# Adding the destination row on GpSimd instead of TensorE, in six of twenty blocks of each attention head

## The diff under test

GpSimd gets a loop over the heads, in which it adds `rb2` to `r2` for blocks 1, 5 and 8 of each half into the same ring `ex`, with a semaphore `pooled` of its own. TensorE's matmuls for these blocks are gone; ScalarE reads SBUF there instead of PSUM. In the first head of a layer, blocks 1 and 5 of the first half stay lean blocks on VectorE, so that head has four such blocks instead of six. The queue that reloads `rb2` also waits for `pooled`.

```diff
@@ -44,11 +44,15 @@
 
 
 ADD_AT = [3, 7, 9]
-ADDS, TURNS = 2 * len(ADD_AT), 2 * (T - len(ADD_AT))
+POOL_AT = [1, 5, 8]
+ADDS, POOLS = 2 * len(ADD_AT), 2 * len(POOL_AT)
+TURNS = 2 * T - ADDS - POOLS
 
 
 FIRST_LEAN = [0, 1, 2, 3, 4, 5, 7, 9]
 MORE = len(FIRST_LEAN) - len(ADD_AT)
+FEWER_POOLS = sum(s in FIRST_LEAN for s in POOL_AT)
+FEWER_TURNS = MORE - FEWER_POOLS
 FIRST_BLOCK = 6
 STREAM, STREAM_TO = 3, 7
 BEHIND = 4
...
@@ -64,9 +68,19 @@
     return lean_block(h, j) or j % T in ADD_AT
 
 
+def pool_block(h, j):
+
+    return not lean_block(h, j) and j % T in POOL_AT
+
+
 def of_vector(h, j):
 
     return sum(vector_block(h, v) for v in range(j))
+
+
+def of_pool(h, j):
+
+    return sum(pool_block(h, v) for v in range(j))
 
 
 def of_lean(h, j):
...
@@ -150,8 +164,8 @@
             zp_ready=NC * T, z_ready=NC * T, ones=1, spilled=[16 * HT * spill] * 2, elt_ready=3 * told, elt_sb=3 * told, scaled=1, el_out=16 * told,
             elb_in=[16 * n for n in of_rest], r_ready=heads, rt_ready=laid, rt_sb=laid, r_out=[16 * n for n in of_dma],
             el_spread=3, r_first=1, r_spread=2, row1_sb=2, row2_sb=2,
-            rb_in=[16 * n * own for n in of_dma], relued=(2 * T * heads - len(FIRST_LEAN)) * self.batched, t_ready=(TURNS * heads - MORE) * self.batched,
-            added=(ADDS * heads + MORE) * self.batched, rb2_in=[16 * n * self.batched for n in of_rest],
+            rb_in=[16 * n * own for n in of_dma], relued=(2 * T * heads - len(FIRST_LEAN)) * self.batched, t_ready=(TURNS * heads - FEWER_TURNS) * self.batched,
+            added=(ADDS * heads + MORE) * self.batched, pooled=(POOLS * heads - FEWER_POOLS) * self.batched, rb2_in=[16 * n * self.batched for n in of_rest],
             er_in=[16 * n * self.batched for n in of], r2_in=[48 * heads * self.batched] * 2, z_in=[16 * n * spill for n in of_dma], e_ready=2 * T * heads, leaned=2 * T * heads * (not self.batched),
             p_ready=2 * T * heads, p_free=2 * heads * (not self.batched), ag_ready=banks, out_done=banks, stored=[(8 * banks - 16) * (heads > 1 and not self.batched)] * 2)
         self.since = {k: [0, 0] if isinstance(v, list) else 0 for k, v in self.totals.items()}
...
@@ -655,11 +671,13 @@
                 if not isinstance(i, int) or i > 0:
                     e.wait_ge(L.added, L.since["added"] + ADDS * (h - 1) + MORE)
                     apart(e)
+                    e.wait_ge(L.pooled, L.since["pooled"] + POOLS * (h - 1) - FEWER_POOLS)
+                    apart(e)
                 if not first:
                     e.dma_start(L.rb2[u], over(r_rows[h, T:2 * T, :].rearrange("t p -> (t p)"))).then_inc(L.rb2_in[u], 16)
                 for half in range(2):
                     if not first:
-                        e.wait_ge(L.t_ready, L.since["t_ready"] + TURNS * (h - 1) + TURNS // 2 * (half + 1) - MORE)
+                        e.wait_ge(L.t_ready, L.since["t_ready"] + TURNS * (h - 1) + TURNS // 2 * (half + 1) - FEWER_TURNS)
                         apart(e)
                     for v in range(3):
                         e.dma_start(L.r2[half][P:P + 1, v, :],
...
@@ -856,10 +874,33 @@
                         e.dma_start(by_tile(L.dst)[:, j, bass.ds(h * L.D, L.D)],
                                     L.og[j % 2][:, 0:L.D]).then_inc(L.stored[j % 2], 16)
 
+            def pool_head(h, u, i):
+                for j in range(2 * T):
+                    if not pool_block(h, j):
+                        continue
+                    half, s = j // T, j % T
+                    if isinstance(h, int) and h == 0:
+                        e.wait_ge(L.row2_sb, L.since["row2_sb"] + 2)
+                    elif j == POOL_AT[0]:
+                        e.wait_ge(L.rb2_in[u], L.since["rb2_in"][u] + 16 * (i + u))
+                    e.wait_ge(L.relued, L.since["relued"] + heads_before(h, 2 * T, 2 * T - len(FIRST_LEAN)) + j - of_lean(h, j) + 1)
+                    e.wait_ge(L.p_ready, L.since["p_ready"] + 2 * T * h + j + 1)
+                    apart(e)
+                    e.tensor_tensor(L.ex[j % 4], L.r2[half][0:P, s % 3, :], L.rb2[u][:, half * HALF:(half + 1) * HALF],
+                                    ALU.add).then_inc(L.pooled, 1)
+
             if L.spill:
                 with e.Fori(0, L.H - 1) as h:
                     store(h)
                 store(L.H - 1)
+            if L.batched:
+                pool_head(0, 0, 0)
+                pool_head(1, 1, 0)
+                with e.Fori(1, L.H // 2 - 1) as i:
+                    for u in range(2):
+                        pool_head(2 * i + u, u, i)
+                for u in range(2):
+                    pool_head(L.H - 2 + u, u, L.H // 2 - 1)
 
         def moe_gpsimd(e, M):
 
...
@@ -1172,7 +1213,7 @@
 
             def batched_head(h, u, first, last):
                 for j in range(2 * T):
-                    if not vector_block(h, j):
+                    if not vector_block(h, j) and not pool_block(h, j):
                         exponents(h, j)
                     if j >= BEHIND:
                         sum_block(h, (j - BEHIND) // T, (j - BEHIND) % T)
...
@@ -1436,8 +1477,12 @@
                 if vector_block(h, j):
                     e.wait_ge(L.added, L.since["added"] + heads_before(h, ADDS, ADDS + MORE) + of_vector(h, j) + 1)
                     src = L.ex[j % 4]
+                elif pool_block(h, j):
+                    e.wait_ge(L.pooled, L.since["pooled"] + heads_before(h, POOLS, POOLS - FEWER_POOLS) + of_pool(h, j) + 1)
+                    src = L.ex[j % 4]
                 else:
-                    e.wait_ge(L.t_ready, L.since["t_ready"] + heads_before(h, TURNS, TURNS - MORE) + j - of_vector(h, j) + 1)
+                    e.wait_ge(L.t_ready, L.since["t_ready"] + heads_before(h, TURNS, TURNS - FEWER_TURNS)
+                              + j - of_vector(h, j) - of_pool(h, j) + 1)
                     src = block_exponents(j)
                 e.wait_ge(L.p_ready, L.since["p_ready"] + 2 * T * h + j + 1)
                 apart(e)
```

More of the change, by code:

```diff
@@ L173, in __init__ @@
         self.added = signals["added"]
+        self.pooled = signals["pooled"]
         self.rb2_in = signals["rb2_in"]
@@ L322, in graph_transformer @@
             added=sem("added"),
+            pooled=sem("pooled"),
             rb2_in=[sem("rb2_in0"), sem("rb2_in1")],
```

## The program it belongs to

```python
def _gat_layer(x, W, attn_l, attn_r, bias, src, dst, num_heads, head_dim, use_elu):
    z = (x @ W).reshape(N, num_heads, head_dim)
    el = jnp.sum(z * attn_l, axis=-1)
    er = jnp.sum(z * attn_r, axis=-1)
    e = jax.nn.leaky_relu(el[src] + er[dst], NEG_SLOPE)
    m = jax.ops.segment_max(e, dst, num_segments=N)
    ex = jnp.exp(e - m[dst])
    denom = jax.ops.segment_sum(ex, dst, num_segments=N)
    alpha = ex / denom[dst]
    msg = alpha[:, :, None] * z[src]
    out = jax.ops.segment_sum(msg, dst, num_segments=N)
    ...
x = _gat_layer(node_features, W0, al0, ar0, b0, src, dst, 12, 64, True)
x = _gat_layer(x, W1, al1, ar1, b1, src, dst, 12, 64, True)
x = _gat_layer(x, W2, al2, ar2, b2, src, dst, 1, 768, False)
```

## Baseline

| what | value |
|---|---|
| time, median of 3 runs | 3276.16 us (3274.57 to 3277.33) |
| span of the profiled execution | 3280.7 us |
| PE (TensorE matmul) busy | 2891.6 us, 88% |
| PEld (weight load, overlaps PE) busy | 2149.3 us, 66% |
| DVE (VectorE) busy | 1927.6 us, 59% |
| ACT (ScalarE) busy | 1123.6 us, 34% |
| POOL (GpSimd) busy | 133.5 us, 4% |

### Its profile

The page is one execution under the profiler, slowest core; times in us unless marked ns, Lnnn a source line. Parts: engine busy times, 40 slices in busy tenths (PEclk is TensorE's granted clock), DMA queues, the critical chain, the costliest instruction groups (busy, mean ns, idle before and its releaser), DMA issues.

```text
span 3280.7 us, 45229 instructions
## 1 busy us (share of the span) xinstructions
PE 2891.6 (88%) x14595; PEld 2149.3 (66%) x14596; DVE 1927.6 (59%) x3779; ACT 1123.6 (34%) x1805; POOL 133.5 (4%) x187
## 2 busy tenths in 40 slices
PE   6877899999969999996978869979999999896994
PEld 4544688888558888854656634458888555565773
DVE  7747999995699999646542134486643234533012
ACT  1111577776237777722103311122111211201110
POOL 0000000000000000000001120000000000000113
PEclk9979799999979999998979989989999999897997
DMA  2000111111011111100125542112222210113436
GB/s 70 0 33 24 56 48 48 57 50 52 0 47 54 49 46 46 42 26 17 50 93 179 198 147 71 45 62 78 76 80 80 83 50 13 36 57 138 174 134 208
DMA packets 81797, 230.97 MB, mean 70 GB/s; under 512 B 14333, under 2 KB 27079, under 8 KB 79177
## 3 DMA queue, kind: packets, MB, share of 16 engines
q1 hardware_dynamic: 58410, 165.02, 13.8%
q0 software_dynamic: 16144, 47.16, 4.8%
q10 hardware_dynamic: 7125, 17.28, 1.5%
HBM read 177.71 MB, written 54.43 MB: 71 GB/s over the span
## 4 chain that ended last, share of the span: by engine, by line
PE 39%; DVE 6%; DMA 4%; issue 2%; ACT 1%; POOL 1%; SPq 0%; ACTq 0%; DVEq 0%; POOLq 0%
PE psum L1137 15%; PE psum L1009 10%; PE psum L1265 4%; PE psum L1274 4%; PE psum L1104 2%; DVE arena L1697 1%; PE psum L1213 1%; DMA arena<-xn_rows,arena 1%; DMA arena<-y_rows,arena 1%; POOL arena L898 1%; PE psum L1252 1%; DVE arena L1820 1%; DMA arena<-raw 0%; ACT arena L1523 0%; PE psum L1247 0%
## 5 line engine op out<-in xcount | busy, mean ns | idle before, releaser
L1009 PE MATMUL psum<-arena 128*125 128x384 f32 (+1 forms) x1776 | 642.0, 521 | 4.6 <-ACT arena L1356 4.4
L1168 PEld LDWEIGHTS psum<-arena 125*125 125x125 f32 x4800 | 585.6, 193 | 58.3 <-DVE arena L1833 7.0
L1168 PE MATMUL psum<-arena 125*125 (+1 forms) x4800 | 579.8, 274 | 5.7 <-DVE arena L1833 5.7
L1009 PEld LDWEIGHTS psum<-arena 128*125 128x125 f32 x1776 | 333.4, 190 | 286.3 <-issue 115.1
L1137 PE MATMUL psum<-arena 125*125 125x256 f32 (+3 forms) x2040 | 510.0, 411 | 4.9 <-DVE arena L1883 4.3
L1137 PEld LDWEIGHTS psum<-arena 125*125 125x125 f32 x2040 | 382.2, 188 | 122.5 <-DVE arena L1883 4.5
L1833 DVE SCALAR_TENSOR_TENSOR arena<-arena,edge_counts 125x625 f32<-125x625 f32 x480 | 382.1, 806 | 78.3 <-ACT arena L1444 78.3
L1157 PE MATMUL psum<-arena,spread 126*125 126x313 f32 (+1 forms) x1304 | 422.0, 447 | 6.8 <-DMA arena<-r_rows 6.4
L1431 ACT ACTIVATE arena<-arena,el 125x625 f32<-125x625 f32 x464 | 373.8, 806 | 1.1 <-DMA arena<-el_rows 1.1
L1764 DVE CUSTOM_DVE_ANT_0 arena<-arena,no_edge_bias 125x1250 bf16<-125x1250 f32 x250 | 363.7, 1455 | 6.1 <-DMA arena<-el_rows 3.0
L1444 ACT ACTIVATE arena<-psum,el 125x625 f32<-125x625 f32 x326 | 254.9, 782 | 210.7 <-PE psum L1157 200.3
(11 more groups left out here) (219 smaller groups left out, 2608.4 us busy)
## 6 DMA issues: line engine op xcount, KB each, us to landing
arena<-el_rows SPq DMA_DIRECT2D x49, 610.4 KB
arena<-in_L_ffn_W SPq DMA_DIRECT2D x16, 1152.0 KB, 8.8
y_rows<-arena SPq DMA_DIRECT2D x47, 384.0 KB, 2.5
arena<-r_rows SPq DMA_DIRECT2D x22, 610.4 KB
arena<-in_L_w SPq DMA_DIRECT2D x16, 768.0 KB, 6.3
raw<-arena POOLq DMA_DIRECT2D x38, 250.0 KB, 2.9
arena<-raw SPq DMA_DIRECT2D x8, 1000.0 KB
arena<-in_x SPq DMA_DIRECT2D x20, 375.0 KB
```

Of the source, the lines that this page charges most:

```text
L1009: ins = e.matmul(bank[0:P, 0:w], L.xt[u][:, k, :], L.w_sb[:, k, at:at + w], start=(k == 0), stop=(k == L.KT - 1))
L1168: ins = e.matmul(banks[2 + half][0:P, d * 65:(d + 1) * 65], Ph[half][:, s, d * P:(d + 1) * P], L.z[:, s, h, :], start=False, stop=(s == T ...
```

## A guess before measuring

TensorE was taken to bound the twelve-head layers barely, VectorE close behind; 140 GpSimd adds shutting VectorE out for 204 us, less 41 us idle and up to 41 us hidden, gave +122 on 3276: 3398 us, range 3285 to 3450.

## Timing with the edit

The kernel now needs 4.6% more time.

The kernel after takes 3429.05 us (median of 4 runs, 3405.26 to 3445.95) against 3275.6 us before: 1.0457 times as long, 95% interval 1.042 to 1.0495. The profiled execution is the fastest of the four; its span is 3403.6 us, 122.9 us more than before.

What follows compares the result with a forecast made beforehand.

Steps and rivals of the forecast that it cites:

- the relief of TensorE: Twelve-head layers: six groups of four L1157 matmuls, about 7.6 us, leave TensorE per head; at most 1.7 us a head won.
- TensorE sets the pace: Twelve-head layers: in 200 us TensorE is busy 200.0 and VectorE 190.8; a head takes 37.7 us, VectorE filling 36.0.
- shut each other out for whole instructions: Twelve-head layers: assumed that a GpSimd add and a VectorE instruction reading two SBUF tensors block each other for full length.
- The price of an addition: 140 GpSimd adds, 0.80 to 1.46 us each, shut VectorE out for 112 to 204 us; the long add favoured.
- The deductions: Off the shut-out time come 41 us of idle time and up to 41 us of VectorE work on PSUM or tiny tiles.
- The sum: Whole kernel: shut-out time less deductions leaves +30 to +163 us, put near the long add at +122.
- without hindrance: Opposite case: engines do not hinder each other, VectorE's 36.0 us bound a head, time 3235 us; faster was given 0.17.

## Looking back

### Why the kernel became slower, and where the prediction was right and wrong

The main cause: GpSimd's additions hold up VectorE's instructions that read two SBUF tensors, and VectorE's busy time grows by 1.02 us for each of the 140. Before the change TensorE bounded the heads and VectorE was nearly as busy (190.8 us of 200), so the relief of TensorE could win little, and VectorE, lengthened by 142.3 us over the two layers' heads (838.4 to 980.7 us), became the bound: a typical head took 43.4 us with VectorE busy for 42.7, in place of 37.6. The two stretches of heads grew by 120.1 us of the 122.9 us between the two profiled executions. With the 140 additions replaced by fills that only write, at the same places, the kernel took 3278.12 us in place of 3429.05; with the additions made aside into a tile that nobody reads, and TensorE's work untouched, it took 3416.4 us. The second cause, not foreseen and smaller: TensorE's granted clock fell from 0.97 to 0.76 and 0.82 in the heads.

- That TensorE sets the pace and VectorE follows closely: right. A head of the steady kind took 37.6 us with TensorE busy all of it.
- That GpSimd and VectorE, when both read SBUF and VectorE reads two tensors, shut each other out for whole instructions: right, and it carries the result. In one case read from the timeline GpSimd's addition, started during one of VectorE's, ended 1.16 us after it, and VectorE's weight instruction, started in the meantime, took 1.90 us in place of 0.80 and ended 0.66 us after GpSimd's. The Trainium skill says in "SBUF — State Buffer", section "Who interferes with whom", that a VectorE instruction with two SBUF inputs contends with a GpSimd one that reads SBUF and not with one that only writes it. The runs agree: in the three kernels with GpSimd reading, the weight instruction took 1078 to 1085 ns in the mean; with GpSimd only writing, at most 814 ns.
- The price of an addition, put between 0.80 and 1.46 us with the weight on 1.46, 204 us in all: in its bounds, but too high. The shortest addition took 1.287 us; as an estimate, 140 of that length are 180 us. The Trainium skill, "GPSIMD Engine Reference", section "Performance versus the Vector engine", gives 4497 ns for 2048 float32 columns, from which an estimate for 625 is 1.37 us; the traces' 1.29 us is near it.
- The deductions, 41 us of VectorE's idle time and 41 us hidden behind VectorE's work on PSUM or tiny tiles: also too high, and this offset the first. VectorE's busy time grew by 142 us, so of the estimated 180 us about 38 passed beside idle time or work that was not held up; its instruction that reads PSUM and writes 320 columns took 492 ns in the mean before and after. Over the two stretches VectorE's idle time (window less busy) fell by 22 us more, from 87.3 to 65.1. So the deductions came to about 60 us and not 82.
- The sum came to +122 us; the two profiled executions differ by 122.9 us, the medians by 153 us. That the first two agree so well is partly luck: two terms were off in opposite ways, and the profiled execution was the fastest of four. The sum missed part of the typical cost even though the range held the time.
- The step that failed is what the relief of TensorE brings. The forecast said that without hindrance VectorE's 36.0 us would bound a head and the time be 3235 us. With GpSimd only writing, heads at full clock did take 36.3 to 36.4 us, and the last two heads of each layer, which have no maximum to find, took 28.5 to 28.7 us in place of 34.9 to 37.5. The kernel still took 3278.12 us against 3281.82, ratio 0.997 to 1.0017, because with fewer matmuls the granted clock fell to 0.90 and 0.86 and five other heads took 39.6 to 45.8 us. The forecast counted all matmuls at full clock.
- The size of the clock's part in the change: when TensorE made the six blocks' matmuls as well, for nobody, VectorE's busy time stayed the same (981.6 against 980.7 us), the clock rose to 0.92 and 0.94, and the time fell from 3429.05 to 3393.72 us, by 35 us (37 us with each set against its own kernel before). That is the net: the last two heads of each layer were 22 us longer in all with the matmuls back. In the profiled executions, the fastest of each kernel, the net in the two stretches is only 7 us, so the clock's part differs from execution to execution. The Trainium skill says in "TensorE: Matmul & The Clock Gate", section "Part 1: The HAM clock gate", that the throttled state is the default and activity releases it; this case agrees in direction, as the kernel with more matmuls was granted the higher clock.
- What stays open: the kernel with additions aside was 23 us slower than the one in which both engines add, at equal TensorE work, and its clock was lower (0.87 and 0.92); no run tells why. The kernel after spreads wider (3405.26 to 3445.95 us) than the kernel before, and the time follows the clock: the four executions were granted 0.880, 0.872, 0.869 and 0.865 over their whole span, in the order of their times, 3405.26, 3424.74, 3433.37 and 3445.95 us. Why one is granted less than another is open too.

### What to carry to other kernels

GpSimd was no spare engine here for work that reads SBUF, as VectorE was near its limit with instructions that read two SBUF tensors. Charge what VectorE loses (1.02 us for an addition of 625 float32 columns), and compare it with VectorE doing the addition (0.69 us). A fill that only writes SBUF was free of this. Taking matmuls away also lowered TensorE's granted clock, in each of the three kernels that did it; where TensorE is the bound by a small margin, reckon with that before counting its remaining work at the upper level.

### What the runs showed of the hardware

- VectorE's custom maximum over 1250 columns is shut out as well: its longest instruction was 2773 ns in the kernel after, 1.32 us above the median of 1453 ns, the same excess as that of the longest weight instruction (2129 against 805 ns). Shortest, median and longest are in this row of the kernel after:

```profile
L1809 DVE CUSTOM_DVE_ANT_0 arena<-arena,no_edge_bias x250: 1445/1453/2773, 347.5 to 2495.3; 125x1250 bf16<-125x1250 f32 x125
```

- GpSimd filled 125x625 float32 in 620 ns, in 140 instructions between 619 and 624 ns, beside a busy VectorE; its addition of the same shape ranged from 1287 to 2681 ns.
- The granted clock can cost more than the work that holds it up: with 560 matmuls more, whose results nobody used, the kernel was 35 us faster.
